# Local attention layers of an eight-core transformer kernel: projections first, then rounds of four heads

**Profiler page.** The page is one execution under the profiler, slowest core; times in us unless marked ns, Lnnn a source line. Parts: engine busy times, 40 slices in busy tenths (PEclk is TensorE's granted clock), DMA queues, the critical chain, the costliest instruction groups (busy, mean ns, idle before and its releaser), DMA issues. The chain is left out here.

```text
span 1008.6 us, 12258 instructions; the slowest of 8 cores (965.6 to 1008.6 us)
## 1 busy us (share of the span) xinstructions
PE 819.2 (81%) x4376; PEld 504.1 (50%) x4376; DVE 455.8 (45%) x1019; ACT 395.8 (39%) x844; POOL 98.8 (10%) x113
## 2 busy tenths in 40 slices
PE   4797389999976899878977383889977978999697
PEld 2383134443323777755545131556645655665464
DVE  1537556774223445653075534266642214455122
ACT  2320044446643333421232343566733325555231
POOL 0005000000000000000000000343300023222000
PEclk9965578889997899876999887899997877888787
DMA  7358900000030000001000070500000000000000
GB/s 217 105 146 149 248 12 3 1 2 3 1 126 1 1 1 1 1 2 42 1 1 1 24 227 4 174 2 1 1 1 1 0 1 1 1 1 1 1 1 26
DMA packets 29515, 38.55 MB, mean 38 GB/s; under 512 B 5080, under 2 KB 20056, under 8 KB 29328
## 3 DMA queue, kind: packets, MB, share of 16 engines
q1 hardware_dynamic: 29456, 37.78, 14.0%
HBM read 31.75 MB, written 5.92 MB: 37 GB/s over the span
## 5 line engine op out<-in xcount | busy, mean ns | idle before, releaser
L774 ACT ACTIVATE ca_pt<-ca_p_s 128x512 f32<-128x512 f32 (+3 forms) x192 | 79.7, 494 | 112.9 <-PE ca_p_s L686 94.7
L790 DVE TENSOR_REDUCE ca_mp<-ca_p 128x1 f32<-128x512 f32 (+3 forms) x152 | 80.5, 558 | 44.3 <-PE ca_p L664 22.0
L664 PE MATMUL ca_p<-ca_ks,ca_qs 96*128 96x512 bf16 (+3 forms) x152 | 56.5, 393 | 20.2 <-issue 14.2
L683 PE MATMUL ca_p_s<-ca_qs,ca_ks 99*128 99x512 bf16 (+3 forms) x192 | 55.8, 362 | 2.3 <-DMA ca_qs<-ca_mt 2.1
L1547 ACT ACTIVATE lo_pr<-lo_p_s,lo_nm 128x256 f32<-128x256 f32 x80 | 36.9, 473 | 35.8 <-DVE lo_nm L1615 35.8
L664 PEld LDWEIGHTS ca_p<-ca_ks,ca_qs 96*128 96x128 bf16 x152 | 15.7, 107 | 62.8 <-issue 32.6
L695 PE MATMUL ca_p_o<-ca_pt,ca_vg 128*32 128x512 f32 (+3 forms) x384 | 44.8, 542 | 0.7 <-DVE ca_osb L813 0.7
L1615 DVE TENSOR_REDUCE lo_nm<-lo_p_s 128x2 f32<-128x512 f32 x40 | 25.8, 686 | 33.6 <-PE lo_p_s L1430 33.5
L2171 DVE SCALAR_TENSOR_TENSOR ml_hh<-ml_p_a,g_ml_vec,ml_ge 128x320 f32<-128x320 f32 x24 | 13.2, 551 | 59.0 <-ACT ml_ge L2138 59.0
L1386 PE MATMUL lo_p_q<-lo_gx,g_lo_wq 128*128 128x128 f32 x176 | 27.2, 319 | 15.2 <-POOL lo_gx L1362 15.2
L2138 ACT ACTIVATE ml_ge<-ml_p_g,g_ml_vec 128x320 f32<-128x320 f32 x24 | 12.7, 527 | 64.4 <-PE ml_p_g L2102 64.4
(11 more groups left out here) (329 smaller groups left out, 1755.2 us busy)
## 6 DMA issues: line engine op xcount, KB each, us to landing
part_dram<-sp_part SPq DMA_DIRECT2D x12, 256.0 KB, 3.0
g_ml_w<-in_mlp_w_dram SPq DMA_DIRECT2D x2, 1536.0 KB, 14.2
ca_qs<-part_dram SPq DMA_DIRECT2D x18, 128.0 KB, 9.5
ca_ks<-part_dram SPq DMA_DIRECT2D x18, 128.0 KB, 10.0
v_dram<-sp_v SPq DMA_DIRECT2D x2, 1024.0 KB, 5.3
g_wmod<-in_wmod_dram SPq DMA_DIRECT2D x1, 1536.0 KB, 11.5
ca_vg<-v_dram SPq DMA_DIRECT2D x3, 512.0 KB, 12.7
g_tab<-in_tab_dram SPq DMA_DIRECT2D x1, 1536.0 KB, 12.1
```

What stands on the lines that cost most here:

```text
L664: ins = pe.matmul(bank[:, 0:c1 - c0], qs[r][0:R0, j, t * P:(t + 1) * P], ks[r][0:R0, j, c0:c1], start=True, stop=not diag)
L683: ins = pe.matmul(p_s[j][:, c0:512], ks[u][0:R0 + 3, j, kt * P:(kt + 1) * P], qs[u][0:R0 + 3, j, n * 512 + c0:(n + 1) * 512], start=True, ...
L774: act.activation(pt[:, st % 2, j, c0:512], p_s[j][:, c0:512], ACT.Exp).then_inc(s_ex, 1)
L790: dve.tensor_reduce(mp[:, t, c, j:j + 1], bank[:, 0:c1 - c0], AX_X, ALU.max).then_inc(s_mx[n % 2], 1)
```

**Starting point.**

| | us |
|---|---|
| median of 3 runs | 983.3 |
| lowest, highest | 981.03, 992.1 |
| span of the profiled execution, slowest core | 1008.6 |
| spans of its eight cores | 965.6 to 1008.6 |
| busy: TensorE products, weight loads | 819.2, 504.1 |
| busy: VectorE, ScalarE, GpSimd | 455.8, 395.8, 98.8 |

**Reference program.**

```python
h = shift_token(x)                     # second half of the channels from the token before
q, k, v = jnp.split(h @ wqkv, 3, axis=-1)      # 8 heads of 64
q = l2norm(q) * qs;  k = l2norm(k) * ksc
q, k = rotary_xpos(q, k)               # q * cos * scale + rotate_half(q) * sin * scale
o = local_attention(q, k, v)           # 128 queries see their own and the previous 128 keys, causal
x = x + o @ wo
h = layernorm(shift_token(x)); a, g = jnp.split(h @ w1 + b1, 2, axis=-1)
x = x + (a * gelu(g)) @ w2 + b2
```

**Patch.**

`window_stage` is written anew; its two calls remain. Tokens are read in place from `YL` as the stationary operand, so that queries, keys and values all come out with tokens on the partitions, two 512-column products each. Squares are summed per head by VectorE from SBUF; the rotation is three products of VectorE from PSUM with a table (own half, and the two halves crosswise) and an addition on GpSimd. The table `ctab` has cosine, sine, the factor 8 and the learned scales of its layer in it, and is made on GpSimd in the mixing stage, after that stage's loads. Sums of squares gather in `n2`; their roots are taken twice in a layer (`root`), for blocks up to 1 and for blocks 2 to 4. Keys are multiplied by theirs on GpSimd before they are transposed; for queries the root is the scale of the exponential. All projections come first. Then ten rounds R of four heads follow, two to a block a: scores run two rounds ahead, exponentials one ahead, values one behind. The mask is added where the maximum is taken, by one instruction (`tensor_tensor_reduce`) that also writes the scores to SBUF; score, weight and transposed buffers are double. The odd heads' weights are normalised on VectorE, the even heads' on GpSimd. `blk64`, `rot64` and the mask product are gone.

The diff without removed lines, which stand in the kernel above, and without the waits and copies that carry over:

```diff
+        NR, NT, NC = NA * RN, NA + 1, NA + halo
+        EARLY = 2
+        sc = g["X"][:, :, :].rearrange("p r (e m n) -> p r e m n", e=2, m=MH)
+        pr = g["Y"][:, :, 0:T].rearrange("p r (e m n) -> p r e m n", e=2, m=MH)
+        p_t, p_s = ([s.ps(f"{n}{e}") for e in range(2)] for n in ("p_t", "p_s"))
+        p_o, p_w, p_x, p_v = s.ps("p_o"), s.ps("p_w"), s.ps("p_x"), s.ps("p_v")
+        p_k, p_q = p_t, (p_o, p_w)
...
+                def key_sum(b):
+                    pool.wait_ge(s_rdk, kb(b) + 1)
+                    pool.tensor_tensor(xk[:, b + 1, :], xk[:, b + 1, :], t2k, ALU.add).then_inc(s_ak, 1)
...
+                def key_norm(b):
+                    pool.wait_ge(s_ak, kb(b) + 1)
+                    pool.wait_ge(s_nt, rooted(b))
+                    x = heads(xk[:, b + 1, :])
+                    pool.tensor_tensor(x, x, per_head(rn[:, at_k(b):at_k(b) + HEADS]), ALU.mult).then_inc(s_nrk, 1)
+                def normalise(R):
+                    pool.wait_ge(s_rc, 2 * R + 1)
+                    x = pr[:, R % 2, 0, :, :]
+                    pool.tensor_tensor(x, x, per_weight(sm[:, R % 2, 0, :]), ALU.mult).then_inc(s_prp, 1)
...
+                key_sum(2)
+                if halo:
+                    key_norm(-1)
+                key_norm(0)
+                query_sum(2)
+                key_sum(3)
+                key_norm(1)
+                query_sum(3)
+                key_sum(4)
+                query_sum(4)
+                normalise(0)
+                key_norm(2)
+                normalise(1)
+                key_norm(3)
+                normalise(2)
+                key_norm(4)
+                for R in range(3, NR):
+                    normalise(R)
...
+                def project(p_x, w_x, b, sem):
                     for k in range(DK):
+                        ins = pe.matmul(p_x[:, :], tokens(b, k), w_x[:, k, :], start=(k == 0), stop=(k == DK - 1))
+                    ins.then_inc(sem, 1)
+                def project_k(b):
+                    pe.wait_ge(s_rdk, max(0, kb(b) - 1))
+                    project(p_k[b % 2], wk, b, s_pk)
...
+                def turn_keys(b):
+                    pe.wait_ge(s_nrk, kb(b) + 1)
+                    pe.wait_ge(s_xe, key_turn(b))
+                    turn(p_x, xk[:, b + 1, :], s_tx)
...
+                def turn_weights(R, e):
+                    pe.wait_ge((s_prp, s_prd)[e], R + 1)
+                    if R == 0:
+                        pe.wait_ge(s_rdk, NC)
+                    else:
+                        pe.wait_ge((s_td, s_ta)[e], R)
+                    turn(p_t[e], pr[:, R % 2, e, :, :].rearrange("p m n -> p (m n)"), s_tp)
...
+                def scores(R):
+                    a, r = divmod(R, RN)
+                    pe.wait_ge(s_mx, 2 * R)
                     for mi in range(MH):
                         m = r * MH + mi
                         for e in range(2):
                             own = slice(64 * e, 64 * e + 64)
+                            ins = pe.matmul(p_s[e][:, mi * KW:(mi + 1) * KW], qt[own, m, a, :], kt[own, m, a:a + 2, :], start=True, stop=True,
+                                            tile_position=(64 * e, 0))
...
+                if halo:
+                    project_k(-1)
+                project_k(0)
+                if halo:
+                    project_v(-1)
                 project_q(0)
...
+                project_k(1)
                 project_v(0)
...
+                project_q(1)
+                project_k(2)
+                project_v(1)
+                project_q(2)
+                project_k(3)
+                if halo:
+                    turn_keys(-1)
+                project_v(2)
+                turn_keys(0)
+                project_q(3)
+                turn_queries(0)
+                project_k(4)
+                project_v(3)
+                scores(0)
+                turn_keys(1)
+                project_q(4)
+                turn_queries(1)
+                project_v(4)
+                scores(1)
+                for R in range(NR):
+                    a, r = divmod(R, RN)
+                    if R + 2 < NR:
+                        scores(R + 2)
+                    if r == 0 and a + 2 < NA:
+                        turn_keys(a + 2)
+                    if r == 1 and a > 0:
+                        output(a - 1)
+                    turn_weights(R, 0)
+                    if R > 0:
+                        values(R - 1)
+                    turn_weights(R, 1)
+                    if r == 1 and a + 2 < NA:
+                        turn_queries(a + 2)
+                values(NR - 1)
+                output(NA - 1)
...
+                def exps(R, e):
+                    act.wait_ge(s_mx, 2 * R + e + 1)
+                    act.wait_ge(s_tp, max(0, 2 * (R - 2) + e + 1))
                     for mi in range(MH):
+                        h = 2 * (r * MH + mi) + e
+                        act.activation(pr[:, R % 2, e, mi, :], sc[:, R % 2, e, mi, :], ACT.Exp, bias=nm[:, R % 2, e, mi:mi + 1],
+                                       scale=rn[:, at_q(a) + h:at_q(a) + h + 1], accum_out=sm[:, R % 2, e, mi:mi + 1]).then_inc(s_ex, 1)
...
+                def root(late):
+                    of = slice(at_q(EARLY), at_q(NA)) if late else slice(0 if halo else HEADS, at_q(EARLY))
+                    act.wait_ge(s_nt, N_ROOT * late + 1)
+                    act.activation(rn[:, of], n2[:, of], ACT.Ln, scale=float(2 ** LN_SHIFT)).then_inc(s_nt, 1)
+                    act.wait_ge(s_nt, N_ROOT * late + 2)
+                    act.activation(rn[:, of], rn[:, of], ACT.Exp, scale=-0.5, bias=g["bias"][:, 1:2]).then_inc(s_nt, 1)
...
+                square_q(1)
+                square_k(2)
+                value_copy(1)
+                root(0)
+                square_q(2)
+                square_k(3)
+                if halo:
+                    key_copy(-1)
+                value_copy(2)
+                key_copy(0)
...
+                root(1)
+                exps(0, 0)
+                exps(0, 1)
+                for R in range(NR):
+                    a, r = divmod(R, RN)
+                    if R + 1 < NR:
+                        exps(R + 1, 0)
+                    if r == 0 and a > 0:
+                        sums_copy(a - 1)
+                    if R + 1 < NR:
+                        exps(R + 1, 1)
+                    turned(R)
+                    if r == 1 and a + 2 < NA:
+                        query_copy(a + 2)
+                sums_copy(NA - 1)
...
+                def rotate_own(b, p_x, t1, at):
+                    dve.tensor_tensor(heads(t1), heads(p_x[:, :]), turn_table(b, at).to_broadcast([P, HEADS, DH]), ALU.mult)
+                def rotate_low(b, p_x, t2, at):
+                    dve.tensor_tensor(heads(t2)[:, :, 0:half], heads(p_x[:, :])[:, :, half:],
+                                      turn_table(b, at + 1)[:, :, 0:half].to_broadcast([P, HEADS, half]), ALU.mult)
+                def rotate_high(b, p_x, t2, at, sem):
+                    dve.tensor_tensor(heads(t2)[:, :, half:], heads(p_x[:, :])[:, :, 0:half],
+                                      turn_table(b, at + 1)[:, :, half:].to_broadcast([P, HEADS, half]), ALU.mult).then_inc(sem, 1)
...
+                def sums(b):
+                    dve.tensor_reduce(n2[:, first:at_k(b) + HEADS], sq[:, which, :].rearrange("p x (h d) -> p (x h) d", d=DH),
+                                      AX_X, ALU.add).then_inc(s_ss, 1)
...
+                def maxima(R, e):
+                    dve.wait_ge(s_sc, 2 * R + e + 1)
+                    dve.wait_ge(s_ex, max(0, 4 * (R - 2) + 2 * (e + 1)))
+                    for mi in range(MH):
+                        dve.tensor_tensor_reduce(sc[:, R % 2, e, mi, :], p_s[e][:, mi * KW:(mi + 1) * KW], mk, 1.0, -3.0e38, ALU.add, ALU.max,
+                                                 mx[:, R % 2, e, mi:mi + 1]).then_inc(s_tt, 1)
...
+                def limits(R, e):
+                    dve.wait_ge(s_tt, 4 * R + 2 * (e + 1))
+                    dve.scalar_tensor_tensor(nm[:, R % 2, e, :], mx[:, R % 2, e, :], -1.0, mine, ALU.mult, ALU.mult).then_inc(s_mx, 1)
+                def normalise(R):
+                    dve.wait_ge(s_rc, 2 * R + 2)
+                    x = pr[:, R % 2, 1, :, :]
+                    dve.tensor_tensor(x, x, per_weight(sm[:, R % 2, 1, :]), ALU.mult).then_inc(s_prd, 1)
...
+                    prepare(b)
+                floor(0)
+                prepare(2)
+                prepare(3)
+                for part in range(3):
+                    rotate_k(4, part)
+                maxima(0, 0)
+                maxima(0, 1)
+                limits(0, 0)
+                limits(0, 1)
+                for part in range(3):
+                    rotate_q(4, part)
+                sums(4)
+                floor(1)
+                maxima(1, 0)
+                maxima(1, 1)
+                limits(1, 0)
+                inverse(0, 0)
+                limits(1, 1)
```

(61 more changed lines are left out.)

468 lines of the change are left out of this document (172 added, 296 removed).

**Outcome.** Run time went down by 5.9%.

The changed kernel took 925.3 us (median of 4 runs, 921.28 to 941.04) against 982.2 (4 runs): a ratio of 0.9405, 95% interval 0.9339 to 0.9471, 57 us less. In some executions of either kernel some cores are granted a lower clock and the time is some per cent longer; such runs are left out of a ratio that has an interval.

A forecast was written before the change was run, and what follows sets the result against it. TensorE was taken to bound the layers before, VectorE the rounds after, at 5.24 us; savings of 53 us (slow core) and 45 (quick), middle taken as 49.5, off the 983.3 median gave 934 us; range 915 to 957, chance 0.8.

The forecast's parts named there:

- the forecast's band: Whole kernel: the prediction's own outcome, 925 to 942 us, given a chance of 0.44.
- rival (a): Rounds: no collision of the normalising products, or cheaper pairs of masked maxima, 914 to 925 us; chance 0.13.
- the middle of 53 and 45: Both layers: savings of 53 us on the slow core and 45 on a quick one, middle taken as 49.5.
- block 4's sums: Layer 1 projections: block 4's sums of squares end at 42.2 us, with first maxima and limits (2.4) between its halves.
- TensorE was the bound before: Layers: TensorE, busy 18.42 of a 19.07 us window, bounds; its block falls to 14.2, five blocks by some 21 us.
- VectorE becomes the bound of the rounds: Rounds of four heads: VectorE's work 4.48 us against TensorE's 4.30; with the collision a round takes 5.24.
- The collision: Rounds: VectorE's normalising product beside GpSimd's, both from SBUF, takes about 1.45 us instead of 0.69, +0.76 a round.
- Layer 1 summed: First layer, start to the MLP's first product: 100.2 us against 127.6, so 27.4 less.
- Layer 2, 96: Second layer on a quick core: 96 us, 18 less than 114.0, as it lacks block -1.
- The slow core: Second layer at a mean clock of 0.81: 100 us against 125.5, with some 4 us more for projecting.
- ctab at nothing: Mixing stage: the 7.6 us of table products on GpSimd cost nothing, hidden by TensorE's last products; otherwise up to 3.8.
- Rival (d): Rounds: TensorE's clock sits at 1.2 GHz, 994 us, or 1034 with projections; chance 0.04, plus 0.03 for just cancelling the gain.

The follow-up runs named there:

- one table in the kernel before: Kernel before the change, with the table set holding both logarithm and exponential named in every stage, so no load at its 22 roots: 1001.2 us, ratio 0.987.
- table and queries: Changed kernel with the logarithm-and-exponential table set everywhere and later queries turned before the odd heads' weights: 939.4 us, ratio 0.918.
- exponentials first: Changed kernel with round 0's exponentials before the second roots and its weights turned before round 2's scores: 920.6 us, ratio 0.9387.
- five roots and one table: Changed kernel with the logarithm-and-exponential table set everywhere, queries turned earlier and roots taken five times a layer: 927.4 us, ratio 0.914; layer 2 82.3 us.
- its sister: Changed kernel with the same table set and earlier query turn, but roots taken twice a layer: 939.4 us, ratio 0.918; layer 2 82.4 us.
- the added transposes: Changed kernel with each round's even-head weights transposed twice on TensorE, same result: 961.8 us, ratio 0.949; a pair of rounds 10.91 us.

**Why the prediction was right, and where it was not.**

The forecast of 934 us missed by 9; its range held the time. The time lies on the border between the forecast's band (925 to 942) and rival (a) (914 to 925), and it got there by errors that partly cancel, so the nearness is in part luck. (Two slips of my sums, the middle of 53 and 45, which is 49, and block 4's sums, which come to 42.4, move nothing.) By its own steps:

- **TensorE was the bound before; its block falls from 18.4 to 14.2.** Right. The pair takes 9.30 and the projections of a block 5.15, 14.45 in all, and the run with one table in the kernel before shows that ScalarE's 22 loads cost its layers at most 0.5 us.
- **VectorE becomes the bound of the rounds, 5.24.** Wrong; the length, 5.02 in a pair with turns, was near by chance, and the mean distance of GpSimd's products over rounds 1 to 8 was 4.63. VectorE was busy 86% of such a pair, as I had written, but TensorE 93%, where I had near 80%. On VectorE the pair of a masked maximum is 0.35 by distance of starts, not 0.50 (its accumulator read lies beside the next maximum's end), and half of the collisions fall away: 4.3 a round. On TensorE I spread the turns of keys and queries over ten rounds, though they fall into three pairs, and a group of transposes takes 0.54 in the mean, not 0.49: 4.65 instead of 4.30, and a wait of 0.37 on top.
- **The collision, 0.76 a round.** The mechanism is shown: VectorE's product ends 0.55 after GpSimd's, as in the earlier trace rows, whether it began with it or 0.35 later. It hits about half of the rounds, because GpSimd's lasts 1.04 and not 1.27 and the odd heads' exponentials often come 1.1 later. No pair was longer for it. The Trainium skill's rule (SBUF — State Buffer, Who interferes with whom), that the second to start waits for the first, agrees with these rows; whether the wait counts is for the path to tell. Rival (a)'s condition came true: cheaper pairs, and half of the collisions. With VectorE as the bound at 4.3 a round my sum would have come to 917; TensorE's dearer list made up for part of it.
- **Layer 1 summed, 100.2 against 94.9.** Sums of block 0 at 12.5 instead of 14.4: half clock lasted 4.5 us, not 8 (rows below). Blocks 1 to 4 ended 2.1, 2.6, 2.9 and 3.2 early, the second roots 3.5 early, with the first exponential at 41.8, not 45. Rounds 1 to 7 took 32.4 instead of 36.7; from round 8 to the MLP it took 12.0 instead of 9.5, since round 9 waits for its exponentials of 0.58 instead of 0.47, and its last turn of weights stands behind round 8's values on TensorE.

```profile
621.40:625.85 4.45, 4.40 (x5) 1.85 (x6) 0.00 (x0) 1.88 (x2) 0.00 (x0) 0.50 0.77 235
625.85:633.00 7.15, 7.15 (x18) 3.26 (x17) 4.87 (x11) 1.79 (x3) 2.67 (x3) 1.00 1.04 397
```

- **Layer 2, 96 against 87.6.** Of the 8.4 us, 5.3 are those of layer 1. The rest is a mis-sized term of its own, the difference of the two layers: 4.2 us by my sum, 7.3 as measured, for layer 2 begins at full clock (1.00 over its first 3.7 us, 0.50 in layer 1).
- **The slow core, 100 us.** No core of this execution ran layer 2 at 0.81. In the run with table and queries some did, and took 95.8 instead of 82.4 us, 13 more where I had put 4: with TensorE the bound, most of its clock is paid. A pair took 11.17 instead of 9.55, with TensorE busy 11.01 of it. By estimate, 87.6 + 13.4, the changed kernel's layer would take 101 on such a core, near my 100 only because two misses cancel. The layer, and a pair of it, on core 0:

```profile
784.91:880.71 95.80, 89.32 (x501) 58.70 (x501) 58.17 (x185) 46.74 (x122) 30.43 (x27) 0.79 0.00 1
833.20:844.37 11.17, 11.01 (x89) 8.76 (x89) 8.75 (x31) 6.87 (x21) 3.97 (x4) 0.81 0.01 1
```

- **ctab at nothing.** Right, with the collision I had put at up to 3.8: VectorE's updates last 3.89 and 3.21 instead of 0.75 beside GpSimd's, and the stage keeps its 27.83 us, for VectorE's next work waits for TensorE.

```profile
589.06 7.28 POOL L2086 TENSOR_TENSOR g_ctab<-g_tab,g_gam 128x1536 f32<-128x1536 f32 x2 [18.95 <-DMA g_ml_vec<-in_mlp_vec_dram]
589.15 3.89 DVE L2154 SCALAR_TENSOR_TENSOR g_X<-mx_oo,g_MOD,g_X 128x512 f32<-128x512 f32 x1
...
593.68 3.21 DVE L2154 SCALAR_TENSOR_TENSOR g_X<-mx_oo,g_MOD,g_X 128x512 f32<-128x512 f32 x1
...
598.73 0.69 DVE L2151 TENSOR_TENSOR mx_oo<-mx_p_w,mx_rr 128x512 f32<-128x512 f32 x1 [1.84 <-PE mx_p_w L2109]
```

- **Rival (d), the clock.** From round 2 on the rounds run at 1.00, but after the second roots each layer has some six us at or near half clock, in rounds 0 and 1. How much of that is on the path in the changed kernel wasn't measured; in the run with exponentials first one such fall cost 1.2 us. The version with five roots and one table keeps 1.00 all through layer 2 and is only 0.1 us shorter than its sister at 0.98.

So most of the gain is TensorE's: its busy time fell by 26.6 us in layer 1 (108.5 to 81.9) and by 21.7 in layer 2 (97.9 to 76.1), of 32.7 and 26.4 in all; of the rest 2.5 a layer is the copy ahead of its first product. No run put a removed product back alone; that work on TensorE counts one for one is shown by the added transposes. The rounds, the batches and the copies only had to stay below it, and the batches only spare the new order loads that the old one had hidden.

**What to carry over.**

Write the list of every engine over one period of the pipeline, turns and copies in the period in which they really fall; two engines within 10% of each other are told apart by loading each a little on the chip, not by adding up prices. A collision or a load has a price only where its engine is waited for: 22 table loads cost two layers half a microsecond in one order, and three pairs of them 5 to 9 us a layer in the other. Before work is batched to save table loads, look for a table set that holds both functions.
